# Turning the logits in 32x32 blocks on VectorE instead of on TensorE, in a two-stage attention and convolution kernel

### What does this kernel compute?

```python
# x: (8, 32, 128, 128) float32
x = x + _L0_conv_ref(_gn(x), w_phi, w_theta, w_g, w_mask)      # _gn: normalisation over each channel
x = x + _L1_conv_ref(_gn(x), w_qk, weight, temperature)

def _L0_conv_ref(x, w_phi, w_theta, w_g, w_mask):              # c = 32, ic = 16, n = h * w // 2
    phi1 = softmax(conv1x1(x, w_phi).reshape(b, -1), axis=1).reshape(b, c, n)
    g1 = softmax(conv1x1(x, w_g).reshape(b, -1), axis=1).reshape(b, c, n)
    theta = conv1x1(x, w_theta).reshape(b, c, n)
    att = einsum('bcn,bdn->bcd', g1, phi1)
    y = einsum('bcd,bdn->bcn', att, theta)
    return einsum('bihw,oi->bohw', y.reshape(b, ic, h, w), w_mask)

def _L1_conv_ref(x, w_qk, weight, temperature):                # K = 3
    q, k = split(conv(x, w_qk, stride 3), 2)                   # each l2-normalised per sample
    attn = correlation of q (padded by 2) with k at 5 x 5 shifts, (B, C, C, 5, 5)
    ak = conv(attn, weight), l2-normalised over each sample and channel
    return relu(conv(x, weight + ak * temperature, one kernel per sample, padding 1))
```

### What does the change do?

The logits are no longer transposed by TensorE. VectorE transposes them in blocks of 32x32 from one half of `raw` into another, piece by piece, and ScalarE takes the exponentials in place in SBUF. `attend` reads its pairs of blocks in the new layout, with as many matmuls as before. The order of the step is new as well: the convolution units and filler matmuls are spread differently, the strided convolution is split in two halves after `attend`, all four apply rounds stand ahead of the correlation, and VectorE's statistics of the next input and its `finish` calls are moved. No convolution units are left behind the placing of the kernel.

```diff
-        raw = sb("raw", [P, 2, 4, BANK])
+        raw = sb("raw", [P, PIECES + 1, 2 * BANK])
...
-        logits = raw[:].rearrange("p s m e -> p s (m e)").rearrange("p s (i n b) -> p s i n b", i=2, b=HALVES * IC)
+        logits = raw[:, 0:PIECES].rearrange("p n (i e) -> p n i e", i=2)
+        sq_junk = raw[:, PIECES, 0:QB * QSET]
...
-            def turn_logits(t, i):
-
-                s, h = i // 2, i % 2
-                if i == 0:
-                    pe.wait_ge(logit_out, per(t, CHUNKS, CHUNKS))
-                if i >= 2:
-                    pe.wait_ge(exp_done, per(t, 2 * PIECES, 2 * i - 2))
-                for m in range(2):
-                    for g in range(PPC):
-                        mm = nc.tensor.transpose(wide[:, 2 * (i % 2) + m, g * P:(g + 1) * P],
-                                                 raw[:, s, 2 * m + h, g * P:(g + 1) * P], ident)
-                mm.then_inc(logit_turned, 1)
...
             def attend(t):
 
-                for r in range(PARITIES):
-                    pe.wait_ge(exp_done, per(t, 2 * PIECES, 4 * r + 4))
-                    for i in range(8):
-                        for u in range(2):
-                            pairs = slice(4 * i + 2 * u, 4 * i + 2 * u + 2)
-                            mm = nc.tensor.matmul(
-                                ps_att[64 * u:64 * u + 64, :], logits[:, r, 1, pairs, :], logits[:, r, 0, pairs, :],
-                                start=(r == 0 and i == 0), stop=(r == 1 and i == 7))
+                for n in range(PIECES):
+                    pe.wait_ge(exp_done, per(t, 2 * PIECES, 2 * n + 2))
+                    for a in range(8):
+                        here = logits[:, n, :, 64 * a:64 * a + 64]
+                        mm = nc.tensor.matmul(ps_att[64 * (a % 2):64 * (a % 2) + 64, :], here[:, 1], here[:, 0],
+                                              start=(n == 0 and a < 2), stop=(n == PIECES - 1 and a >= 6))
                 mm.then_inc(att_done, 1)
...
                     nc.tensor.transpose(ps_maxT, mx2[:], ident).then_inc(max_turned, 1)
-                    turn_logits(t, 0)
+                fill(1)
+                idle(1)
+                if first:
                     pe.wait_ge(max_across, per(t, 1, 1))
                     nc.tensor.matmul(ps_max, const("ones", 1), gmx[:], start=True, stop=True
                                      ).then_inc(max_spread, 1)
-                    turn_logits(t, 1)
-                fill(3)
-                idle(2)
-                if first:
-                    turn_logits(t, 2)
-                    turn_logits(t, 3)
-                fill(2 if first else 5)
-                idle(1)
-
-                def make_qk():
+                fill(8)
+                idle(7)
+                if first:
+                    attend(t)
+                if kern:
                     if first:
-                        pe.wait_ge(exp_done, per(t, 2 * PIECES, 3 * PIECES // 2))
-                    strided_conv(k, 1 - slot)
-
-                if kern and conv:
-                    make_qk()
-                if first:
-                    attend(t)
-                if kern and not conv:
-                    make_qk()
-                idle(1)
-                if kern:
-                    pe.wait_ge(qk_out, per(k, 2, 2))
-                    turn(k, (0, 1), range(QB))
+                        pe.wait_ge(logit_out, per(t, CHUNKS, CHUNKS))
+                    strided_conv(k, 1 - slot, (0,))
                 if first:
                     pe.wait_ge(part_done, per(t, 1, 1))
                     nc.tensor.matmul(ps_den, const("ones"), part2[:], start=True, stop=True
                                      ).then_inc(den_done, 1)
-                fill(2)
-                idle(1)
+                if kern:
+                    strided_conv(k, 1 - slot, (1,))
                 if not kern:
                     pe.wait_ge(weights_in, 16)
+                    idle(1)
                 if first:
 
                     pe.wait_ge(att_out, per(t, 1, 1))
@@ -697,19 +670,23 @@
                                      ).then_inc(y1_done, 1)
                 if ahead:
                     column_mean(own[0][:, 0:1], ps_mean, x_own, t + 1, x_mean)
+                fill(2)
+                if kern:
+                    pe.wait_ge(qk_out, per(k, 2, 2))
+                    turn(k, (0, 1), range(QB))
+                if first:
+                    pe.wait_ge(y1_out, per(t, 1, 1))
+                    nc.tensor.matmul(ps_z, weight("theta", 64), y1_sb[:], start=True, stop=True
+                                     ).then_inc(z_done, 1)
+                fill(1)
+                if ahead:
+                    column_mean(spread[0][:], ps_var, x_spread, t + 1, x_var)
                 fill(1)
                 if kern:
                     pe.wait_ge(q_halo, per(k, 32, 32))
                     pe.wait_ge(q_dup, per(k, 2, 2))
                     turn(k, (2,), (-2, -1, QB, QB + 1))
-                if first:
-                    pe.wait_ge(y1_out, per(t, 1, 1))
-                    nc.tensor.matmul(ps_z, weight("theta", 64), y1_sb[:], start=True, stop=True
-                                     ).then_inc(z_done, 1)
-                if ahead:
-                    column_mean(spread[0][:], ps_var, x_spread, t + 1, x_var)
-                fill(2)
-                if kern:
+                    fill(1)
 
                     if ahead:
                         pe.wait_ge(x_vareps, per(t + 1, 1, 1))
@@ -723,6 +700,11 @@
                 next(applied, None)
                 if kern:
                     idle(3)
+                if kern and first:
+                    next(applied, None)
+                    next(applied, None)
+                    fill(1)
+                if kern:
                     pe.wait_ge(k_shifted, per(k, 128, 128))
                     correlate()
                 next(applied, None)
...
+                def turn_logits(n):
+
+                    if first:
+                        if n:
+                            dve.wait_ge(logit_turned, per(t, PIECES, n))
+                        V.transpose(logits[:, n].rearrange("p i (gh o) -> p gh i o", o=IC),
+                                    raw[:, n + 1].rearrange("p (h g w) -> p g h w", h=HALVES, w=2 * IC)
+                                    ).then_inc(logit_turned, 1)
+
                 if first:
                     dve.wait_ge(logit_out, per(t, CHUNKS, CHUNKS))
                     V.tensor_reduce(mx2[:], mx[:], AX.X, ALU.max).then_inc(max_own, 1)
+                turn_logits(0)
+                if first:
                     dve.wait_ge(max_turned, per(t, 1, 1))
                     V.tensor_reduce(gmx[:], ps_maxT.rearrange("p (j t o) -> p t j o", t=2, o=IC), AX.XY, ALU.max
                                     ).then_inc(max_across, 1)
@@ -952,14 +946,24 @@
                 if first:
                     dve.wait_ge(max_spread, per(t, 1, 1))
                     V.tensor_scalar(neg_max[:], ps_max, -1.0, None, ALU.mult).then_inc(max_ready, 1)
+                turn_logits(1)
                 finish(2)
+                turn_logits(2)
+                finish(3)
+                turn_logits(3)
                 if ahead:
                     dve.wait_ge(x_loaded[1 - slot], slot_loads(t + 1, 1 - slot))
-                    x_link = x_stats_own(t + 1, x_stats_bn(1 - slot, range(CHUNKS)))
+                    x_stats_bn(1 - slot, range(0, 2))
+                finish(4)
+                if ahead:
+                    x_stats_bn(1 - slot, range(2, 3))
                 if first:
 
                     dve.wait_ge(exp_done, per(t, 2 * PIECES, 2 * PIECES))
                     V.tensor_reduce(part2[:], part[:], AX.X, ALU.add).then_inc(part_done, 1)
+                if ahead:
+                    x_link = x_stats_own(t + 1, x_stats_bn(1 - slot, range(3, CHUNKS)))
...
-                        r, h = n // 2, n % 2
-                        act.wait_ge(logit_turned, per(t, PIECES, 2 * r + 2))
-                        turned_in = wide[:, 2 * (n % 2):2 * (n % 2) + 2, :].rearrange(
-                            "p b (m i o) -> p i (b m) o", i=2, o=IC)
+                        act.wait_ge(logit_turned, per(t, PIECES, n + 1))
                         for i in range(2):
-                            A.activation(logits[:, r, i, :, IC * h:IC * (h + 1)], turned_in[:, i],
-                                         ACT.Exp, bias=neg_max[:, i:i + 1],
+                            A.activation(logits[:, n, i], logits[:, n, i], ACT.Exp, bias=neg_max[:, i:i + 1],
                                          accum_out=part[:, i, n:n + 1]).then_inc(exp_done, 1)
```

More of the change, by code:

```diff
@@ L125, in build @@
         conv_w = [sb(f"conv_w{s}", [P, HALVES, K, 64]) for s in range(2)]
-        sq_junk = sb("sq_junk", [P, QB * QSET])
         bn = [sb(f"bn{i}", [P, CHUNKS, 6]) for i in range(2)]
@@ L496, in make_logits, with strided_conv @@
                             mm.then_inc(logit_bank, 1)
-            def turn_logits(t, i):
```

(28 more changed lines are left out.)

### Where does the old version spend its time?

The page is one execution under the profiler, slowest core; times in us unless marked ns, Lnnn a source line. Parts: engine busy times, 40 slices in busy tenths (PEclk is TensorE's granted clock), DMA queues, the critical chain, the costliest instruction groups (busy, mean ns, idle before and its releaser), DMA issues.

```text
span 491.6 us, 8889 instructions
## 1 busy us (share of the span) xinstructions
PE 465.9 (95%) x3664; PEld 216.2 (44%) x3664; DVE 257.4 (52%) x681; ACT 202.8 (41%) x403; POOL 25.1 (5%) x37
## 2 busy tenths in 40 slices
PE   5998899989999999999999999999999999789995
PEld 2353353534453445433553456344534454235431
DVE  6757551576167627564557536762565045923321
ACT  1043554356334544374436444554246343612100
POOL 1000000100010001000100001000100000000000
PEclk9999799999999999999999999999999999979999
DMA  8901860189039914693449523980329141501144
GB/s 227 211 0 40 174 131 28 50 183 203 28 93 206 231 38 117 146 241 87 113 90 258 131 62 86 250 195 22 101 50 206 47 118 27 136 10 44 45 113 102
DMA packets 51860, 57.02 MB, mean 116 GB/s; under 512 B 5686, under 2 KB 42444, under 8 KB 50892
## 3 DMA queue, kind: packets, MB, share of 16 engines
q1 hardware_dynamic: 51820, 56.45, 49.1%
HBM read 17.95 MB, written 16.78 MB: 71 GB/s over the span
## 4 chain that ended last, share of the span: by engine, by line
PE 85%; DVE 6%; ACT 3%; SPq 2%; DMA 2%; issue 1%; POOL 0%; ACTq 0%; POOLq 0%
PE conv_ps L440 33%; PE wide L518 12%; PE mats L538 6%; PE wide L507 6%; PE wide L573 5%; PE conv_ps L643 4%; PE wide L492 4%; PE mats L556 3%; PE wide L528 2%; ACT raw L1117 2%; PE mats L544 2%; DVE band L897 2%; PE cols L450 2%; DVE bn L932 1%; DMA xin<-x 1%; PE mats L462 1%
## 5 line engine op out<-in xcount | busy, mean ns | idle before, releaser
L440 PE MATMUL conv_ps<-band,conv_w 128*64 128x512 f32 x768 | 181.5, 602 | 1.6 <-DVE x L776 1.4
L440 PEld LDWEIGHTS conv_ps<-band,conv_w 128*64 128x64 f32 x768 | 48.3, 135 | 85.5 <-issue 74.7
L776 DVE SCALAR_TENSOR_TENSOR x<-conv_ps,x 128x512 f32<-128x512 f32 x64 | 43.9, 686 | 57.7 <-PE conv_ps L440 57.1
L1117 ACT ACTIVATE raw<-wide,neg_max 128x512 f32<-128x512 f32 x64 | 43.1, 685 | 58.6 <-PE wide L507 58.6
L1047 ACT ACTIVATE band<-x,neg_mr,rstd 64x4096 f32<-64x4096 f32 x15 | 57.0, 3803 | 21.6 <-PE conv_ps L440 13.0
L1134 ACT ACTIVATE x<-wide,mean_x 128x512 f32<-128x512 f32 x64 | 39.5, 686 | 58.9 <-PE wide L573 58.8
L518 PE MATMUL wide<-band,weight_sb 128*64 128x462 f32 (+1 forms) x192 | 59.2, 773 | 3.8 <-DVE band L897 3.8
L932 DVE BATCH_NORM_STATS2 bn<-x 128x6 f32<-128x512 f32 x64 | 40.1, 682 | 33.8 <-ACT x L1134 33.8
L884 DVE TENSOR_SCALAR_CACHE_REDUCE raw<-wide 128x512 f32<-128x512 f32 x64 | 40.4, 688 | 9.5 <-PE wide L492 9.4
L803 DVE BATCH_NORM_STATS2 bn<-xin 128x6 f32<-128x512 f32 x64 | 38.9, 678 | 2.9 <-DMA xin<-x 2.9
L964 DVE COPY sums<-cols 128x2 f32<-128x2 f32 x8 | 1.3, 159 | 63.9 <-PE cols L687 63.9
(11 more groups left out here) (107 smaller groups left out, 376.6 us busy)
## 6 DMA issues: line engine op xcount, KB each, us to landing
out<-x SPq DMA_DIRECT2D x128, 128.0 KB, 2.4
band<-band SPq DMA_DIRECT2D x29, 503.8 KB, 6.1
xin<-x SPq DMA_DIRECT2D x28, 512.0 KB, 8.5
kT<-kT SPq DMA_DIRECT2D x14, 196.0 KB
kT<-kT_ends SPq DMA_DIRECT2D x14, 196.0 KB
xin<-x SPq DMA_DIRECT2D x8, 192.0 KB, 4.4
weight_sb<-weights SPq DMA_DIRECT2D x1, 816.5 KB, 7.5
xin<-x SPq DMA_DIRECT2D x4, 128.0 KB, 5.4
```

The costliest lines, as they stand in the source:

```text
L440: mm = nc.tensor.matmul(conv_ps[64 * h:64 * h + 64, c % CONV_BANKS, :], conv_w[slot][:, h, kw, :], band[slot][h][:, PPC * c:PPC * (c + 1), ...
L776: V.scalar_tensor_tensor(y, conv_ps[:, c % CONV_BANKS, :].rearrange("p (g w) -> p g w", w=W), 0.0, y, ALU.max, ALU.add).then_inc(y_out, 1)
L1117: A.activation(logits[:, r, i, :, IC * h:IC * (h + 1)], turned_in[:, i], ACT.Exp, bias=neg_max[:, i:i + 1], accum_out=part[:, i, n:n + 1]) ...
```

### What were the times without the change?

| | |
|---|---|
| median of 3 runs | 494.23 us (493.82 to 495.84) |
| the profiled execution, time | 493.74 us |
| the profiled execution, span | 491.6 us, granted TensorE clock 0.986 |
| PE busy | 465.9 us (95%) |
| PEld busy | 216.2 us (44%) |
| DVE busy | 257.4 us (52%) |
| ACT busy | 202.8 us (41%) |
| POOL busy | 25.1 us (5%) |
| chain that ended last | PE 85%, DVE 6%, ACT 3%, SPq 2%, DMA 2% |

### What did the forecast say?

TensorE was taken to bound the kernel, so only its time removed, less new waits, counts. Gains of 7.8 us (six middle steps) and 4 (first two), less 2.8 at the end, make 9 us: 485.5 us, range 478 to 493.

### Did it help?

Run time went up by 2.4%.

The changed kernel takes 505.43 us (median, 504.22 to 506.10); the kernel before, measured beside it, 494.02 us. The ratio is 1.0238, with a 95% interval of 1.0204 to 1.0272: 2.4% slower, where 485.5 us had been predicted.

The account below looks back on a forecast made before the run.

Parts of the forecast that it names:

- What TensorE gives up: Removing 32 transposes of each image takes 3.80 us of chain from a middle step, 22.8 us over six steps.
- The turn on VectorE: Each transpose pass on VectorE was estimated at 1.1 us, with VectorE having room for it.
- The strongest way to slower: VectorE turn about 2.2 us, maximum and last exponentials later, some 4 us more per middle step, about 502 us; slower overall 0.11.
- the sum of the waits in a middle step: New waits in each middle step total 2.5 us, so a step gains 1.3 us and six gain 7.8 us.
- maximum behind the first turn: In each middle step the maximum waits behind VectorE's first turn, 0.2 us.
- wait between the apply rounds: Third and fourth apply rounds follow at once and wait for ScalarE, 0.75 us per middle step.
- waiting from the end of the correlation to the next logits: Per middle step: bare scaling of the correlation 0.8 us; placing the kernel, waiting for norm and VectorE, 0.75 us with the variance.
- The first two steps: There the transposes are exchanged mostly for filler matmuls; the two steps gain 4 us together.
- The end: The last image's band wait of 3.8 us loses three convolution units of cover, costing 2.8 us.
- The sum: Whole kernel: 7.8 + 4 - 2.8 = 9 us gained; chances 0.80 faster, 0.09 the same, 0.11 slower.

### Why was the prediction wrong?

**The main cause.** The changed kernel is slower because its new order takes away the work that covered TensorE's waits at the end of each step. In a step at full clock TensorE stands idle for 3.1 us, where it stood idle for 0.04 us, most of it behind the correlation (0.8 us for the scaling, 1.5 us for the norm and the placing) and 0.6 us between the apply rounds. With the turns kept on VectorE and the whole old order put back the time was 486.9 us. With one move on ScalarE alone (the copies of the fourth apply round ahead of the correlation's scaling, everything else as in the changed kernel) the time was 493.0 us in place of 505.4, level with the kernel before at 494.2. With one convolution unit moved in between the apply rounds as well, it was 486.1 us (on another chip, where the kernel before took 493.7).

**What TensorE gives up.** The prediction took the transposes at 3.80 us of chain in a middle step. They are gone and the matmuls of the attention cost what they did, 1.86 us. This step held.

**The turn on VectorE.** 1.1 us was estimated for one; it took 1.234 us. That it would stay off the path held: without any turns the kernel took 506.0 us, the same as with them. The Trainium skill, "VectorE: DVE Perf Modes", section "The three transpose paths", says that VectorE turns 32x32 blocks only and leaves the result in SBUF, which is the layout used here. The "Vector Engine (DVE) Microarchitecture Reference" of the Trainium skill, section 3.8, says the transpose is "Pipelined to sustain one element per cycle per lane"; in this trace a turn of 1024 elements per lane in 1.234 us is 1.2 ns an element, between a statistics pass (512 in 0.68 us, 1.3 ns) and a scaling pass (1024 in 0.808 us, 0.8 ns), and no row shows the length of a cycle.

**The strongest way to slower.** The prediction put it in a turn of 2.2 us. The kernel did become slower, but not in that way. That the 502 us given for it lies near the measured 505.4 is luck: four more us in each of six steps, on top of 485.5, would have made 509.

**The step that failed: the sum of the waits in a middle step.** The prediction made it 2.5 us and expected a step 1.3 us shorter. Five whole steps took 52.6 us each before (103.77 to 366.74) and 53.9 after (104.35 to 374.07): 1.35 us longer. In the step at full clock (52.36 us before, 53.41 after):

| term | predicted | measured |
|---|---|---|
| transposes | -3.80 | -3.80 |
| maximum behind the first turn | 0.2 | not found (no gain without the turns) |
| wait between the apply rounds (its own rows give 2.42 - 1.9 = 0.5) | 0.75 | 0.82 (four rounds 4.74 us, before 3.92) |
| waiting from the end of the correlation to the next logits | 0.8 + 0.75 | 2.8 (7.19 us with 4.36 us of work at the lengths it had before; before 10.09 with 10.05) |
| second group of logits waits for its banks | 0 | 0.96 (2.09 us, before 1.13) |
| the rest, in small pieces | 0 | about 0.3 |

The predicted 0.8 us was the scaling of the correlation and the 0.75 us the norm and the placing, each taken as a wait beside steady work. The scaling was sized right: TensorE's wait for it is 0.84 us. The norm and the placing were not: the remaining 1.95 us stand in place of 0.75. What was overlooked is ScalarE's program order. The last apply round moved ahead of the correlation on TensorE, but its copies stayed behind the scaling on ScalarE, so the statistics, norm and placing of the kernel stayed as late after the correlation as they had been (VectorE's product for the new kernel starts 5.3 us behind it in both, and TensorE is done with the placing and the column mean 7.3 us behind it before, 7.2 after), while the work that had filled that time was gone. Moving the copies took 1.0 us from a step at full clock (53.41 to 52.41).

The second miss is the logits. With no convolution units behind the placing, the next image's logits start at once, while VectorE still waits for the inverse root and its scale factor before it can empty the banks. The row of the logits shows it, 2.09 us for the second group at full clock. This term was read from the traces and not tested by itself.

**The clock.** The prediction had no term for it. In the changed kernel the granted clock of a step was 0.95 to 1.00, in the kernel before 1.00 in every middle step. One stretch at the lower of the two levels (1.2 in place of 2.4 GHz) after the idle time:

```profile
154.00:158.00 4.00, 2.43 (x27) 1.36 (x39) 3.17 (x14) 0.89 (x4) 0.54 (x1) 0.85 0.62 161
158.00:166.00 8.00, 8.00 (x80) 1.81 (x50) 4.67 (x13) 6.89 (x2) 0.55 (x1) 0.65 0.59 131
```

These are windows of the changed kernel with the columns us, busy time of PE, PEld, DVE, ACT and POOL, clock, DMA share, GB/s. TensorE was busy for 2.43 of 4 us, and in the 8 us behind them the clock was 0.65 while it had work all the time. Eight microseconds at 0.65 do the work of 5.2 at 1.00, so this one stretch costs up to 2.8 us; the step around it was 55.28 us, 1.9 longer than the step at full clock. The Trainium skill, "TensorE: Matmul & The Clock Gate", section "Part 1: The HAM clock gate", says that an idle array falls back to half rate and that activity releases it again. The trace agrees in part: the fall follows the waits, but not each time. Two pairs of windows of the changed kernel show it, with the same busy time in the first window of each, the first pair without a fall and the second with one:

```profile
208.00:214.00 6.00, 4.43 (x51) 1.73 (x49) 4.73 (x19) 1.01 (x6) 0.80 (x2) 1.00 0.72 171
214.00:220.00 6.00, 6.00 (x52) 1.59 (x52) 5.00 (x14) 5.41 (x2) 0.28 (x1) 1.00 0.57 130
...
262.00:268.00 6.00, 4.43 (x47) 1.64 (x45) 4.41 (x20) 0.96 (x5) 1.09 (x2) 0.83 0.57 139
268.00:274.00 6.00, 6.00 (x68) 1.80 (x54) 4.84 (x15) 5.97 (x2) 0.00 (x0) 0.88 0.56 130
```

Of the 12.4 us that the move on ScalarE gave back, 7 are put down to the waits of seven steps, at the 1.0 us measured in a step at full clock. The remaining 5.4 us fit the clock, which was 1.00 in the middle steps of that run, but no run separated them.

**The first two steps.** The prediction gave them 4 us. They lost 0.6: the first logits of the third step started at 104.35, before at 103.77. The first step did gain 2.2 us (its successor's logits at 51.10 in place of 53.29). The second lost that and more. Without units to fill it, TensorE waits for ScalarE's turned copies there, and its clock is low afterwards. After:

```profile
77.00:83.00 6.00, 3.61 (x25) 2.51 (x20) 1.81 (x9) 4.49 (x13) 0.55 (x1) 0.89 0.19 53
83.00:92.00 9.00, 9.00 (x72) 2.75 (x71) 5.45 (x10) 2.94 (x5) 1.40 (x1) 0.69 0.23 70
```

**The end.** The prediction gave 2.8 us for cover lost in front of the last image's band. The size was right, but the wait that it named did not grow: it is 3.8 us in both kernels. From the placing of the kernel in the last full step to the end of the span it was 76.2 us before (from 415.4) and 76.3 after (from 427.0), though three convolution units fewer were left to do. The first 36 matmuls of the units behind the placing took 10.50 us at a clock of 0.75; in the kernel before 48 took 10.52 us at 1.00. What set this length was not tested.

**The sum.** -9 us was predicted (from 494.2 this gives 485.2, where 485.5 was written), +11.4 measured. Of the difference of 20.4 us, the first two steps make 4.6 and the six middle steps nearly all the rest.

**Why the old order was no free choice either.** With the turns on VectorE in the old order the kernel took 486.9 us, and not the 470 or so that removed transposes suggest. The strided convolution then waited for the band's DMA, 17.1 us in six steps. With the third and fourth apply rounds put back around the correlation, and one unit with them behind it, it took 496.4 us, and 10.5 us went into waiting for the shifted copies of k. In both places the work taken from TensorE had covered a chain of another engine or of the DMA.

### What carries over to other kernels?

On an engine that is busy all the time, work that is removed is worth its duration only as far as the chains that ran under it are shorter; here 3.80 us of transposes in the old order were worth about 1 us. When an operation is moved on one engine, look up where its consumers stand in the program order of the engine that reads it: a producer that comes earlier gains nothing if its copy still stands behind a later wait. And put a unit of filler work inside each short wait before any is spent elsewhere: one unit moved by two apply rounds was worth 6 to 7 us.

### What did the runs show of the hardware?

- VectorE's transpose of 128x1024 float32 in 32x32 blocks, from SBUF to SBUF with reordered blocks, took 1.223 to 1.246 us in 32 of 32 cases.
- Exponentials of 512 elements took 711 ns in place in SBUF and 685 ns from PSUM with a reordering read: no gain from leaving PSUM.
- A stretch of 4 us in which TensorE was busy for 2.4 us was followed by 8 us with a granted clock of 0.65. The same wait did not bring the clock down in every step: 6 us with 4.43 busy were followed once by 1.00 and once by 0.88. With 1.0 us less waiting in each step the clock stayed at 1.00 in the middle steps.
- The busy time of a matmul group holds waits inside it: 32 logit matmuls at full clock were listed as busy for 2.1 us in place of 1.1 while VectorE was still emptying their banks (the waiting for the banks is read from the order of the rows, not tested).
